# Packed 103x32 value blocks held still while transposed probabilities stream past, and attention batches written out

**Profiler page.** The page is one execution under the profiler, slowest core; times in us unless marked ns, Lnnn a source line. Parts: engine busy times, 40 slices in busy tenths (PEclk is TensorE's granted clock), DMA queues, the critical chain, the costliest instruction groups (busy, mean ns, idle before and its releaser), DMA issues.

```text
span 246.9 us, 5665 instructions
## 1 busy us (share of the span) xinstructions
PE 202.2 (82%) x1517; PEld 169.0 (68%) x1518; DVE 151.3 (61%) x496; ACT 101.3 (41%) x209; POOL 101.6 (41%) x147
## 2 busy tenths in 40 slices
PE   7796799999998769986975485999999999999300
PEld 2444488877876649766874231998999999999300
DVE  3599949778887816896764650554545554545135
ACT  2421556578647455555745310222333222332000
POOL 8168001000207820376137679354454544555400
PEclk9889779999999967999979587999999999999955
DMA  3608992000001100010001141222222222220088
GB/s 99 169 0 343 300 315 77 3 1 0 4 1 38 37 0 0 16 42 19 3 12 49 39 127 41 58 66 67 74 60 60 74 63 69 60 59 9 0 259 251
DMA packets 20131, 18.28 MB, mean 74 GB/s; under 512 B 3207, under 2 KB 16576, under 8 KB 20111
## 3 DMA queue, kind: packets, MB, share of 16 engines
q1 hardware_dynamic: 16687, 13.91, 19.5%
q0 software_dynamic: 2272, 3.75, 4.7%
q10 hardware_dynamic: 1152, 0.37, 0.6%
HBM read 10.54 MB, written 8.43 MB: 77 GB/s over the span
## 4 chain that ended last, share of the span: by engine, by line
PE 52%; DVE 16%; issue 10%; POOL 9%; ACT 6%; DMA 4%; POOLq 1%; SPq 0%; DVEq 0%; ACTq 0%
PE ps_s L959 14%; PE ps_av L832 8%; PE ps_av L968 7%; PE ps_o L968 7%; POOL slots L489 6%; PE ps_t L823 4%; PE ps_s L735 3%; DMA pair_sb<-pairs 3%; PE ps_s L799 2%; PE ps_t L950 2%; DVE sc L1096 2%; DVE mx L1092 2%; PE ps_t L874 1%; ACT rows L604 1%; ACT xn_sb L578 1%
## 5 line engine op out<-in xcount | busy, mean ns | idle before, releaser
L534 POOL DMA_INDIRECT pairs<-yg,xg x39 | 38.2, 980 | 39.7 <-DVE yg L1256 36.8
L489 POOL DMA_INDIRECT slots<-rows,slot x32 | 31.8, 993 | 38.0 <-issue 18.4
L714 ACT ACTIVATE hT<-ps_s 128x512 f32<-128x512 f32 x39 | 23.3, 597 | 57.8 <-PE ps_s L959 57.8
L959 PE MATMUL ps_s<-xgT,w_now 128*128 128x128 f32 x312 | 41.6, 276 | 0.1
L832 PEld LDWEIGHTS ps_av<-vbd,exT 128*128 128x128 f32 x320 | 40.6, 205 | 1.4 <-issue 1.4
L832 PE MATMUL ps_av<-vbd,exT 128*128 128x99 f32 (+1 forms) x320 | 41.6, 286 | 0.0
L959 PEld LDWEIGHTS ps_s<-xgT,w_now 128*128 128x128 f32 x312 | 37.9, 192 | 0.4 <-DVE xgT L1242 0.3
L1092 DVE TENSOR_REDUCE mx<-ps_s 128x8 f32<-128x616 f32 x32 | 25.3, 792 | 9.6 <-PE ps_s L799 9.1
L1249 DVE COPY w_now<-w_sb 128x512 f32 x39 | 17.3, 445 | 19.0 <-issue 15.5
L823 PE MATMUL ps_t<-ident,ex 128*128 128x128 f32 x160 | 26.3, 299 | 1.3 <-ACT ex L678 1.1
L1096 DVE TENSOR_TENSOR sc<-ps_s,mx 128x616 f32<-128x616 f32 x32 | 25.6, 799 | 1.3
(11 more groups left out here) (162 smaller groups left out, 252.0 us busy)
## 6 DMA issues: line engine op xcount, KB each, us to landing
xg<-slots SPq DMA_DIRECT2D x39, 65.0 KB, 1.9
pairs<-zeros SPq DMA_DIRECT2D x4, 512.0 KB, 4.4
w_sb<-in_L_ffn_w SPq DMA_DIRECT2D x1, 2048.0 KB, 11.7
pair_sb<-pairs SPq DMA_DIRECT2D x3, 512.0 KB, 5.3
x_sb<-in_x SPq DMA_DIRECT2D x4, 256.0 KB, 7.1
out<-out_sb SPq DMA_DIRECT2D x3, 256.0 KB, 2.9
pairs<-yg,xg POOLq DMA_INDIRECT x39, 2.2
slots<-rows,slot POOLq DMA_INDIRECT x32, 2.3
```

The lines of the kernel that those rows point to most:

```text
L489: pool.indirect_dma_start(slots, bass.IndirectOffsetOnAxis(ap=slot[k][:, t, c:c + 1], axis=0), rows[:, t, :], None, bounds_check=ROWS - 1, ...
L534: pool.indirect_dma_start(pairs, bass.IndirectOffsetOnAxis(ap=xg[:, u, D + 1:D + 2].bitcast(U32), axis=0), yg[:, u % 4, :], None, bounds_c ...
L714: act.activation(hT[:, u % 2, :], ps_h[u % 2], ACT.Gelu).then_inc(h_used, 1)
L959: m = pe.matmul(ps_h[par][:, P * c:P * (c + 1)], w1_now[:, par, P * c:P * (c + 1)], xgT[:, par, :], start=True, stop=True)
```

**Starting point.**

| what | value |
|---|---|
| timed executions | 246.12, 248.22, 250.09 us |
| the profiled execution, its span | 246.9 us |
| busy: PE / PEld / DVE / ACT / POOL | 202.2 / 169.0 / 151.3 / 101.3 / 101.6 us |
| 40 to 60 us (attention, inside the span): PE / DVE / ACT / POOL busy | 19.44 / 16.91 / 14.72 / 0.70 us, granted clock 1.00 |
| 80 to 100 us (attention): PE / DVE / ACT / POOL busy | 16.09 / 11.64 / 10.80 / 7.32 us, granted clock 0.83 |
| 120 to 130 us (attention): PE / DVE / ACT / POOL busy | 8.36 / 7.23 / 6.13 / 2.02 us, granted clock 0.83 |
| 150 to 246.9 us (experts): PE busy | 79.24 us of 96.90, granted clock 0.92 |

**Task.**

```python
def attn(query, key, value, key_padding_mask):          # query = layernorm(x)
    q, k, v = ...                                       # x @ W + b, 16 heads of 8
    scores = einsum('bhqd,bhkd->bhqk', q, k) / sqrt(8)
    scores = where(mask, -inf, scores)
    w = softmax(scores, axis=-1)
    return merge_heads(einsum('bhqk,bhkd->bhqd', w, v)) @ Wo + bo
def ffn(x):
    probs = softmax(x @ router_w + router_b)            # 8 experts and identity
    top_v, top_i = top_k(probs, 2)
    ...
    return sum over chosen experts of gate * (gelu(x @ w1[e]) @ w2[e]) + gate_identity * x
x = x + attn(layernorm(x), ctx, ctx, mask)
out = x + ffn(layernorm(x))
```

**Modification.** The product is turned round. Per group of four heads, 308 probabilities are transposed in three blocks of 103 columns (twelve transposes a tile); a 103x32 block of values (`vst`) or of the key mask by head (`sst`) is held still, and 128 queries stream past. Four groups write to four bands of 32 PSUM partitions, so the result comes out transposed, with the sums of the probabilities repeated for every column of a head; VectorE takes a 128x128 reciprocal and multiplies straight into `avT`, and the transpose of the result and its copy are gone. The values are spread over fewer columns. The loop over batches is written out and every batch has its own row buffers and slots. The router's constants and the last batch's first norm on VectorE stand behind maxima of batch 0.

```diff
@@ GpSimd
-            pool.memset(vbd[:, :, :, NH3 * (DH + 1):VC], 0.0).then_inc(consts, 1)
+            pool.memset(vst[:, :, :, :], 0.0).then_inc(consts, 1)
@@ buffers and order
-        rows1 = [sb(f"rows1_{i}", [P, TT, RW]) for i in range(2)]
-        rows2 = [sb(f"rows2_{i}", [P, TT, RW]) for i in range(2)]
+        rows1 = [sb(f"rows1_{i}", [P, TT, RW]) for i in range(B)]
+        rows2 = [sb(f"rows2_{i}", [P, TT, RW]) for i in range(B)]
-            with eng.Fori(1, B - 1) as n:
+            for n in range(1, B - 1):
                 for t in range(TT):
                     step("mid", n, t)
@@ ScalarE, norm2
                 for t in tiles:
-                    if not isinstance(r, int) or 0 < r < B - 1:
-                        act.wait_ge(sent[t], m * 32)
-                        if t == 0:
-                            act.wait_ge(base_ready, m)
-                            act.wait_ge(rowb_ready, m * 3)
@@ ScalarE, each tile
-                if kind != "first" or t >= 2:
-                    attn_t(i - 2, t % 2)
-                    copy_fill(number, exT[:, par, P * a:P * z], ps_t[bank][:, 0:P * (z - a)])
+                    copy_fill(number, exT[0:PC, par, p, :], ps_t[bank][0:PC, :])
@@ TensorE, each tile
-                    for c in range(a, z):
-                        m = pe.transpose(ps_t[bank][:, P * (c - a):P * (c - a + 1)], ex[:, par, P * c:P * (c + 1)],
-                                         ident[:, :])
+                    for g in range(G):
+                        at = GK * g + PC * p
+                        m = pe.transpose(ps_t[bank][0:PC, P * g:P * (g + 1)], ex[:, par, at:at + PC], ident[:, :])
-                    for c in range(*PIECES[p]):
-                        v = vflat[:, bass.ds((b * NCH + c) * VC, VC)]
-                        m = pe.matmul(ps_av[:, (DH + 1) * head0[c]:(DH + 1) * head0[c] + VC],
-                                      exT[:, par, P * c:P * (c + 1)], v, start=c == 0, stop=c == NCH - 1,
+                    for g in range(G):
+                        pe.matmul(ps_av[GD * g:GD * (g + 1), 0:P], vst[0:PC, p, b * G + g, :],
+                                  exT[0:PC, par, p, P * g:P * (g + 1)], start=p == 0, stop=p == NP - 1,
+                                  skip_group_check=True)
+                    for g in range(G):
+                        m = pe.matmul(ps_av[GD * g:GD * (g + 1), P:2 * P], sst[0:PC, p, b, :],
+                                      exT[0:PC, par, p, P * g:P * (g + 1)], start=False, stop=p == NP - 1,
                                       skip_group_check=True)
-                pe.transpose(ps_o[:, 0:P], av[:, par, :], ident[:, :]).then_inc(at_full, 1)
@@ VectorE
-                link(dve.reciprocal(rsum[:, :], AV[:, :, DH]))
-                dve.tensor_tensor(av[:, par, :].rearrange("p (h d) -> p h d", d=DH), AV[:, :, 0:DH],
-                                  rsum[:, :].unsqueeze(2).to_broadcast([P, H, DH]),
-                                  ALU.mult).then_inc(av_ready, 1)
+                link(dve.reciprocal(rsum[:, :], ps_av[:, P:2 * P]))
+                dve.tensor_tensor(avT[:, par, :], ps_av[:, 0:P], rsum[:, :], ALU.mult).then_inc(av_ready, 1)
-            dve.wait_ge(consts, 14)
-            dve.tensor_copy(iota9[:, :], iota9i[:, :])
-            ...
+            def router_constants():
+                ...
+                if t == 3 and kind == "first":
+                    router_constants()
+                    refine1(slice(NT - TT, NT), 3)
```

More of the change, by code:

```diff
@@ L23, in __init__ @@
     def __init__(self, eng, sem):
-        self.eng, self.sem, self.base, self.local, self.loop = eng, sem, 0, 0, None
+        self.eng, self.sem, self.count = eng, sem, 0
     def link(self, ins):
-        self.local += 1
+        self.count += 1
         ins.then_inc(self.sem, 1)
[L30 to L40, removed]
+        self.eng.wait_ge(self.sem, self.count)
 def build(nc, x, ctx_in, mask, wq, bq, wk, bk, wv, bv, wo, bo, wr, rb, w1, w2, out, slots, pairs):
@@ L60, in build @@
     GK = HG * NK
+    NP = 3
+    PC = -(-GK // NP)
+    HKP = HK + 4
     FC = F // P
@@ L70, in build @@
     MAXT = NTOK // P
-    LINKS = 28
     CHUNKS = [(b * TT, (b + 1) * TT) for b in range(B - 1)] + [(NT - TT, NT - 2), (NT - 2, NT)]
     assert D == P and S % P == 0 and H * DH == D
[L75 to L80, removed]
+    GD = HG * DH
+    assert GD == 32 and PC <= P and NP * PC - GK < HKP - HK
+    assert all(PC * p // NK >= p and (PC * (p + 1) - 1) // NK <= p + 1 or p == NP - 1 for p in range(NP))
     es = ExitStack()
@@ L100, in build @@
         kbd = sb("kbd", [P, HG, NK])
[L103 to L108, removed]
+        vst = sb("vst", [P, NP, B * G, GD])
+        sst = sb("sst", [P, NP, B, GD])
+        v_sb = sb("v_sb", [NK, B * G, GD])
+        repeat = sb("repeat", [NK, NP * PC])
+        headrow = sb("headrow", [P, NP, HG])
+        headcols = sb("headcols", [P, NP, HG, DH])
         hm16 = sb("hm16", [P, H])
@@ L127, in build @@
         ex = sb("ex", [P, 2, HKP])
-        exT = sb("exT", [P, 2, HKP])
+        exT = sb("exT", [P, 2, NP, G * P])
         mx = sb("mx", [P, 2, H])
-        av = sb("av", [P, 2, D])
         avT = sb("avT", [P, 2, P])
-        rsum = sb("rsum", [P, H])
+        rsum = sb("rsum", [P, P])
         st1 = sb("st1", [P, NT, 6])
@@ L152, in build @@
         lsum = sb("lsum", [P, TT, 1])
-        oh = [sb(f"oh{i}", [P, TT, 2, E1]) for i in range(2)]
+        oh = [sb(f"oh{i}", [P, TT, 2, E1]) for i in range(B)]
         prod = sb("prod", [P, TT, 2, E1])
@@ L159, in build @@
         rank = sb("rank", [P, TT, E1])
-        slot = [sb(f"slot{i}", [P, TT, 2], U32) for i in range(2)]
+        slot = [sb(f"slot{i}", [P, TT, 2], U32) for i in range(B)]
         g8 = sb("g8", [P, TT, 2])
@@ L257, in build @@
         ORDER["tail"] = [0, 1, 2] + list(LN2_FILLS) + [20, 21, 22]
-        PRE_XN, PRE_Q, PRE_V = B, B + 1, B + 2
-        FIRST_FILL = B + 3
+        PRE_XN, PRE_Q = B, B + 1
+        FIRST_FILL = B + 2
         MID_FILL = FIRST_FILL + len(ORDER["first"])
@@ L275, in part, with stage @@
         def part(r):
-            if isinstance(r, int) and r >= B - 1:
+            if r >= B - 1:
                 return B - 1, range(TT - 1, TT) if r == B else range(TT - 1)
             return r, range(TT)
+        def stage(r):
+            return "tail" if r >= B - 1 else "last" if r == B - 2 else "mid"
         def buf(r):
-            return int(isinstance(r, int) and r >= B - 1)
+            return min(r, B - 1)
         def x2n_fills(r):
-            if isinstance(r, int) and r == B:
+            if r == B:
                 return [(FILLS["x2n'"], [TT - 1])]
@@ L292, in router_fill, with spread_of @@
         def router_fill(r, what):
[L294 to L298, removed]
+            return fill(stage(r), r + 1, FILLS[what + "'" if r == B else what])
         def slots_of(r):
             _, tiles = part(r)
-            return slice(tiles[0], tiles[-1] + 1), TT if isinstance(r, int) and r == B else 0
+            return slice(tiles[0], tiles[-1] + 1), TT if r == B else 0
+        def spread_of(p):
+            return (ps_av, ps_o)[p // 2][0:PC, 2 * P * (p % 2):2 * P * (p % 2 + 1)]
         def stand_alone(eng):
@@ L404, in _ @@
                                base=DH - 1, pattern=[[DH, H]], channel_multiplier=-1).then_inc(consts, 1)
-            pool.memset(repeat[:, HK:HKP], 0.0).then_inc(consts, 1)
+            pool.memset(repeat[:, GK:NP * PC], 0.0).then_inc(consts, 1)
             pool.wait_ge(consts, 1)
-            pool.tensor_copy(repeat[:, 0:HK].rearrange("p (h k) -> p h k", k=NK),
-                             ident[0:NK, 0:NK].unsqueeze(1).to_broadcast([NK, H, NK])).then_inc(consts, 1)
+            pool.tensor_copy(repeat[:, 0:GK].rearrange("p (h k) -> p h k", k=NK),
+                             ident[0:NK, 0:NK].unsqueeze(1).to_broadcast([NK, HG, NK])).then_inc(consts, 1)
             chain.link(pool.memset(headrow[:, :, :], 1.0))
             chain.link(pool.affine_select(out=headrow[:, :, :], in_=headrow[:, :, :], compare_op=ALU.is_ge,
-                                          fill=0.0, base=0, pattern=[[P, NCH], [-NK, H]],
+                                          fill=0.0, base=0, pattern=[[PC, NP], [-NK, HG]],
                                           channel_multiplier=1))
             pool.affine_select(out=headrow[:, :, :], in_=headrow[:, :, :], compare_op=ALU.is_ge, fill=0.0,
-                               base=NK - 1, pattern=[[-P, NCH], [NK, H]],
+                               base=NK - 1, pattern=[[-PC, NP], [NK, HG]],
                                channel_multiplier=-1).then_inc(consts, 1)
             pool.wait_ge(consts, 5)
[L421 to L424, removed]
+            pool.tensor_copy(headcols[:, :, :, :], headrow[:, :, :].unsqueeze(3)
+                             .to_broadcast([P, NP, HG, DH])).then_inc(consts, 1)
             pool.memset(ones_b[:, :], 1.0).then_inc(consts, 1)
@@ L461, in xb, with destinations @@
```

(126 more changed lines are left out.)

33 lines of the change are left out of this document (4 added, 29 removed).

**Effect.** Faster: a run takes 3.6% less time than it did.

The changed kernel took 239.69 us (median, 237.07 to 241.65), the kernel before 249.16 us beside it: by the ratio 0.9637, 95% interval 0.9554 to 0.972, about 9 us less. Measured once more beside later runs, the ratio was 0.9704 (0.9659 to 0.9748), 7.3 us less. Ratios are of undisturbed executions; the profile shown here is of the one that took 240.73 us, a disturbed one, so where whole lengths are compared a second profile of the changed kernel (235.6 us span) is used.

What follows compares the result with a forecast made beforehand. Attention was taken as bound by TensorE where undisturbed, with VectorE close behind. Savings of 5 (product), 8 (buffers), 2.5 (constants) and 0.7 us (last projection), about 16 us, gave 232 us, range 222 to 246.

Steps and rivals of the forecast that it cites:

- The own buffers: Before the norm of two batches: own row buffers remove the wait for GpSimd, 3.90 us of ScalarE idle; 8 us with lost clock.
- The turned product: Attention tiles: 48 overlapping passes at about 1.9 us replace 2.37 us and a transpose; 0.3 us a tile, 5 us over 16.
- VectorE, with a wider reciprocal, then takes over: Attention tile: some 0.5 us saved on TensorE, but VectorE becomes the bound, so only 0.3 us was counted.
- The prediction's 5.1 us a tile: Attention from 40 to 60 us: TensorE, busy 19.44 of 20 us, was taken as the bound at some 5.1 us a tile.
- The constants: Batch 0: constants ahead of the first maximum hold VectorE from 18.6 to 23.5 us; moved behind it, 2 to 3 us return.
- The shorter way to the last projection: Way to the last projection: being shorter, it was counted as worth 0.7 us.
- The strongest way to the other side: Attention products: bands do not overlap, 48 passes take 5.1 us a tile, 279 us in all; slower by over 2% had 0.15.

**Why the prediction was right, and which terms were wrong.**

The forecast was 232 us, in a range of 222 to 246, and faster; the kernel took 239.69 us. The direction holds, but the sum was too favourable by some 8 us, and one of its terms had the wrong sign. The range held because that error, some 8 to 9.5 us for the one term, is smaller than the 14 us that the range left above the forecast.

**The main cause.** The gain comes from the wait for GpSimd ahead of two norms, which own row buffers and the written-out batches take away together. With these two alone, the kernel took 237.96 us against 247.69, 9.7 us less (10.4 by the ratio); the whole change brought 0.9637 and 0.9704 of the time before, 7.3 to 9 us. Until tile 10 of 16 that run's maxima stand where they stood before (81.25 and 81.32 us); one tile later, behind the norm that had waited 3.90 us for GpSimd to finish with the shared rows, they are 5.1 us earlier. How the two share the gain is open, for the loop was not written out by itself. With the buffers shared again in the changed kernel, it took 243.01 us, 3.3 to 5 us more, with 2.2 us of the wait in place of 5.8. Part of the rest is the loop's: inside it GpSimd's first send started 3.35 us after the rows' places with the experts (slots) were known, and 1.0 us after them with the batches written out. The prediction counted nothing for that.

**The own buffers, forecast at 8 us: right in mechanism.** With the batches written out and nothing else they gave 9.7 us, in the changed kernel 3.3 to 5. The prediction took the first wait of 3.90 us for both batches; the second was 1.88, 5.8 us together. What is more lies behind the first wait: TensorE's granted clock was 0.72 from 90 to 100 us in the kernel before (a mean of time at 2.4 GHz and at 1.2), after 3.91 us of idle time, and 1.00 from 80 to 120 us in the run with written-out batches and own buffers alone. It was low again from 126 us, where twenty passes of the products took 3.54 us instead of 2.37; that followed a wait of 1.16 us for VectorE, and whether it belongs to the buffers is not shown.

**The turned product, forecast at 5 us gained: wrong, it lost 2.8 to 4.5 us.** With the old product put back and everything else as changed, the kernel took 234.54 us, 0.9522 of the time before. The step that failed is the price of the wider reciprocal.

- "VectorE, with a wider reciprocal, then takes over" named the right engine, but counted only 0.2 us a tile for it (0.3 us of a saving of 0.5 were kept). The reciprocal went from 128x16 to 128x128 and from a median of 256 to 925 ns, 0.67 us a tile, and a plain tile grew from 4.28 to 5.00 us. With a copy of the same shape in its place (259 ns, the division left out) the tile took 4.32 us and the kernel 232.89 us, 0.9374 of the time before. That isolates the cost: it is the reciprocal, and not the banded products or the wider transposes.
- TensorE was taken as the bound because it was busy 19.44 of 20 us. That is true of some tiles only. With the old product and all else as changed, VectorE waited for the products in 8 of 16 tiles, 6.9 us together, and in a plain tile it ran without a gap. TensorE's saving was larger than forecast (48 passes in 1.52 us where 1.9 were counted, from 2.37), and the waits shrank to 1.2 to 3.0 us, but in the plain tiles nothing waited for it. With the copy in place of the reciprocal, the turned product was 1.5 points ahead of the old one, at the edge of the intervals. (The prediction's 5.1 us a tile, which its sum does not use, was 5.4 on average for the four tiles from 40.50 to 61.96 us.)

The Trainium skill bears on the reciprocal: "VectorE: DVE Perf Modes", section "First, the fixed hardware budget", says that the reciprocal runs as an iterative divide with a repeat count of 8. The traces agree in that it takes 3.6 times as long as a copy of the same shape (925 and 259 ns): from 16 to 128 columns it grew by 669 ns, about 6 ns a column.

The clock may have a part: the mean granted clock of the changed kernel's executions was 0.907 to 0.933, with the old product put back 0.925 to 0.948. With the copy it was 0.917 to 0.940 and the kernel was the fastest of all, so the clock is not the main part; no run separates it.

**The constants, forecast at 2 to 3 us: not contradicted, and not shown clear of noise.** The first maximum came 6.4 us earlier, and most of that was given back within batch 0. With the old product, the run with late constants took 234.54 us and that with early ones 237.96, and in their traces the late ones lead by 7.2 us at tile 0, 3.45 us at tile 4 and 3.45 us when the experts begin. As ratios, each to the kernel before beside it, that is 0.6 points, 1.5 us, with overlapping intervals, so 1.5 to 3.5 us is all that can be said. In the changed kernel, putting them back ahead cost 0.3 to 0.9 points, 0.7 to 2.2 us, not beyond the intervals.

**The shorter way to the last projection, 0.7 us,** was not tested by itself; no run shows the term.

**The strongest way to the other side,** bands that don't overlap at 5.1 us a tile, did not happen: the passes of four bands overlapped, 1.52 us for 48.

The sum as measured by ratios: 10.4 us from the written-out batches and buffers and 1.5 from the constants, less 2.8 to 4.5 for the product, gives the 7.3 to 9 us of the whole change. The terms are steps between the same runs, so that they add up is no check of its own; taken in another order they differ, as the buffers do (3.3 to 5 us in the changed kernel).

**What to carry to other kernels.**

Before work is moved to relieve a busy engine, lay the next engine's instructions of one unit end to end: here VectorE's row was without gaps in the plain tiles, so there the 0.67 us added to it were paid in full and TensorE's saving paid nothing, and the waits that it shortened in the other tiles were worth less than the reciprocal cost. Price an operation that becomes wider by its own kind, since a reciprocal doesn't scale as a copy or a multiplication of the same shape does. A buffer that a slow last reader holds is worth a second copy when the writer is on the path: it removes the wait and the low clock after it. Look also at when that reader starts: GpSimd began 2.3 us earlier once the batches stood outside the hardware loop.

**What the runs showed of the hardware.**

- VectorE's reciprocal from PSUM: 256 ns for 128x16, 925 ns for 128x128; a 128x128 copy from PSUM 259 ns, a 128x128 multiplication 291 ns.
- Four bands of output columns overlap: eight passes of 128 float32 columns in bands start 0.22 us apart, 27 ns a pass, where eight full passes of 128 columns take 0.90 us in the expert stage, 112 ns each, 4.1 times as long. The Trainium skill, "TensorEngine Tiling (Array Packing)", section "Key Properties", says that different tiles can load weights and multiply in parallel; the traces agree.
- VectorE instructions of 9 to 39 columns took 1.00 to 1.25 us in four cases between 18.5 and 23.5 us of the kernel before (others of them 0.14 to 0.16), and 0.16 to 0.18 us in tile 3 of batch 0 of the changed kernel. In the first stretch GpSimd adds the bias to x, some 1.2 us an instruction. When the constants were moved away, the next instructions, of the norm, took 0.84 and 1.19 us instead. The Trainium skill, "SBUF — State Buffer", section "SBUF: two separate sides", says that VectorE, in a two-port mode or with two SBUF inputs, and GpSimd share a pair of ports that one of them holds for a whole instruction; the durations agree with that, and no run here changed GpSimd's part to show it.
- GpSimd's first indirect DMA of a batch started 3.35 us after its slots were ready inside the hardware loop, and 1.0 us after them behind the loop or with the batches written out.
